# Moving the softmax shift rows: a VectorE block transpose and a trip through DRAM in place of a TensorE transpose and a ScalarE copy

**Trace summary.** One profiled execution on the slowest core, in us unless ns is written; L12 is line 12 of the kernel. 1 busy time (PEld: TensorE's weight loads), 2 busy tenths in 40 slices (PEclk: granted clock), 3 DMA queues, 4 the chain that ended last, 5 costly groups with the idle time before them and its releaser, 6 DMA issues. The chain is left out here.

```text
span 1050.0 us, 18247 instructions
## 1 busy us (share of the span) xinstructions
PE 898.7 (86%) x6150; PEld 332.7 (32%) x6150; DVE 880.4 (84%) x1658; ACT 728.5 (69%) x1379; POOL 607.2 (58%) x1110
## 2 busy tenths in 40 slices
PE   4289777889988899989988899989988899889957
PEld 2112222233333233333333333333333333333244
DVE  4998898889988899799988899789988899899224
ACT  2127787778867787678867787668867788778703
POOL 1104844786548844686548854686557855355642
PEclk9658999999999899999999999989999899999978
DMA  5310112011020112012020112011020011000000
GB/s 183 128 33 2 62 52 72 2 45 61 20 82 32 37 45 72 21 39 65 22 81 32 37 46 72 22 41 63 21 81 32 32 51 52 22 2 2 21 21 21
DMA packets 41918, 47.93 MB, mean 46 GB/s; under 512 B 3894, under 2 KB 34402, under 8 KB 41826
## 3 DMA queue, kind: packets, MB, share of 16 engines
q1 hardware_dynamic: 41826, 46.76, 13.9%
HBM read 29.45 MB, written 17.30 MB: 45 GB/s over the span
## 5 line engine op out<-in xcount | busy, mean ns | idle before, releaser
L777 DVE TENSOR_REDUCE row_max<-s 128x1 f32<-128x512 f32 x1024 | 650.2, 681 | 67.8 <-PE s L507 64.5
L647 ACT ACTIVATE probs<-st 128x512 f32<-128x512 f32 x1024 | 556.1, 598 | 126.1 <-PE st L495 122.0
L495 PE MATMUL st<-q_stack,k_stack 32*128 32x512 f16 x1024 | 285.4, 393 | 45.3 <-ACT probs L647 34.9
L518 PE MATMUL o_bank<-probs,v_sb 128*17 128x512 f32 x2048 | 276.4, 613 | 0.7 <-ACT o_sb L670 0.7
L507 PE MATMUL s<-k_stack,q_stack 32*128 32x512 f16 x1024 | 249.3, 399 | 23.2 <-DVE row_max L777 22.1
L495 PEld LDWEIGHTS st<-q_stack,k_stack 32*128 32x128 f16 x1024 | 72.5, 91 | 336.8 <-ACT probs L647 254.8
L1124 POOL TENSOR_TENSOR o_rms<-o_ms,minus_half 128x8 f32<-128x8 f32 x64 | 106.5, 1665 | 5.0
L1105 POOL TENSOR_SCALAR o_mul<-o_scaled,neg_lam 128x128 f32<-128x128 f32 x64 | 39.3, 615 | 106.1 <-DVE o_scaled L803 105.9
L1139 POOL TENSOR_TENSOR gT<-x1n,gT 114x512 f16<-114x512 f32 x48 | 55.6, 1158 | 77.5 <-ACT gT L710 77.5
L576 PE MATMUL d<-x2T,t 128*114 128x512 f16 x336 | 89.8, 390 | 6.3 <-DVE x2T L840 6.3
L507 PEld LDWEIGHTS s<-k_stack,q_stack 32*128 32x128 f16 x1024 | 61.6, 91 | 61.6 <-DVE row_max L777 59.1
(11 more groups left out here) (133 smaller groups left out, 1039.5 us busy)
## 6 DMA issues: line engine op xcount, KB each, us to landing
q_stack<-stack_q SPq DMA_DIRECT2D x64, 128.0 KB, 2.2
k_stack<-stack_k SPq DMA_DIRECT2D x64, 128.0 KB, 2.2
x_pre<-in_x SPq DMA_DIRECT2D x8, 512.0 KB, 4.0
stack_q<-parts SPq DMA_DIRECT2D x8, 512.0 KB, 2.8
stack_k<-parts SPq DMA_DIRECT2D x8, 512.0 KB, 3.2
q_stack<-max_rows SPq DMA_DIRECT2D x256, 2.0 KB
x_res<-in_x SPq DMA_DIRECT2D x8, 512.0 KB, 4.2
out<-x SPq DMA_DIRECT2D x8, 512.0 KB, 2.9
```

The lines of the kernel that those rows point to most:

```text
L495: pe.matmul(st_bank[j][:, :], k_stack[rows, q, chunk * P:chunk * P + P], q_stack[rows, q, :], start=True, stop=True).then_inc(st_ready, 1)
L518: mm = pe.matmul(o_bank[32 * slot:32 * slot + VD + 1, :], v_sb[:, b % 2, c, head, :], probs[:, q % 2, c, slot, :], start=(c == 0), stop=(c ...
L647: act.activation(probs[:, q % 2, chunk, 2 * pair + j, :], st_bank[j][:, :], ACT.Exp, scale=exp_unit).then_inc(exp_done, 1)
L777: dve.tensor_reduce(row_max[:, q % 2, m // 2, max_slot(m, j):max_slot(m, j) + 1], s_bank[S_BANKS[16 * q + 2 * m + j]][:, :], AX.X, ALU.max ...
```

**Old kernel.**

| what | value |
|---|---|
| median of 3 runs | 1051.96 us (1051.26 to 1055.15) |
| profiled execution, its own time | 1051.8 us |
| profiled execution, span of the profile | 1050.0 us |
| granted TensorE clock, mean | 0.948 of full speed |
| TensorE matmul busy | 898.7 us (86%) |
| VectorE busy | 880.4 us (84%) |
| ScalarE busy | 728.5 us (69%) |
| GpSimd busy | 607.2 us (58%) |
| `row_max` reductions, L777 | 1024, 681 ns each |
| exponentials, L647 | 1024, 598 ns each |
| `max_rows` copies, L679 | 64, 574 ns each |

**Task.**

```python
def attn(x):                               # x: layernorm of the input
    q, k = rope((x @ Wq.T).reshape(b, t, 32, 8)), rope((x @ Wk.T).reshape(b, t, 32, 8))
    v = (x @ Wv.T).reshape(b, t, 16, 16)
    p1 = softmax(q1 @ k1 * scale)          # q1, k1: even heads; q2, k2: odd heads
    p2 = softmax(q2 @ k2 * scale)
    o = p1 @ v - lam * (p2 @ v)
    o = o * rsqrt(mean(o * o) + eps) * gamma * (1 - LAMBDA_INIT)
    return o.reshape(b, t, 256) @ Wo.T
x = x + attn(layernorm(x))
y = layernorm(x)
x = x + (silu(y @ w1q.T) * (y @ w3q.T)) @ w2q.T
```

**Change tried.** The split maxima `max_parts` (128 tokens of each of four tiles x 8 columns of fp16) are transposed by VectorE in 32 by 32 blocks in slot 2. A DMA writes the result, 128 x 64 bytes, into the DRAM tensor `shift_rows`; SyncE waits for that write and issues eight DMAs, each of which gathers one 1,024-byte shift row out of 16 pieces of 64 bytes and puts it into `q_stack`. The `MT` jobs of TensorE, the ScalarE copies, `max_rows` and the fp16 identity are gone, and with them 8 of 46 jobs in the order that hands out the two dense PSUM banks.

```diff
@@ placement of jobs
 for _k in range(QUADS):
     _place(8 * _k + 1, "att", "OT", _k)
-    _place(8 * _k + 2, "att", "MT", _k)
@@ tensors
+        shift_rows = nc.dram_tensor("shift_rows", [2, P, 32], F16).ap()
-        identh = sb("identh", [P, P], F16)
-        max_rows = sb("max_rows", [8, 2, T], F16)
+        max_turned = sb("max_turned", [P, 2, 32], F16)
@@ SyncE
             def load_shift(b, q):
 
-                sp.wait_ge(mt_used, 8 * b + q + 1)
-                for slot in range(4):
-                    row = ROWS * slot + SHIFT_ROW
-                    sp.dma_start(q_stack[row:row + 2, q, :],
-                                 max_rows[2 * slot:2 * slot + 2, q % 2, :]).then_inc(shift_loaded[q % 2], 16)
+                sp.wait_ge(max_turn, 8 * b + q + 1)
+                sp.dma_start(shift_rows[q % 2], max_turned[:, q % 2, :]).then_inc(shift_written, 16)
+                sp.wait_ge(shift_written, 16 * (8 * b + q + 1))
+                rows = shift_rows[q % 2].rearrange("(a t s) r -> s t a r", a=4, t=NT)
+                for n in range(8):
+                    row = ROWS * (n // 2) + SHIFT_ROW + n % 2
+                    sp.dma_start(q_stack[row:row + 1, q, :].rearrange("x (t a r) -> x t a r", t=NT, a=4),
+                                 rows[n:n + 1]).then_inc(shift_loaded[q % 2], 16)
@@ TensorE
-                    pe.wait_ge(sem_q, 256 * b + 64 * (q // 2) + 64)
+                    pe.wait_ge(sem_q, 512 * b + 128 * (q // 2) + 128)
...
-                elif name == "MT":
-                    pe.wait_ge(max_split, 8 * b + n + 1)
-                    d16 = d[:, :].bitcast(F16)
-                    for t in range(NT):
-                        mm = pe.transpose(d16[0:8, t * P:t * P + P],
-                                          max_parts[:, t].rearrange("p s x -> p (s x)"), identh[:, :])
-                    mm.then_inc(mt_ready, 1)
@@ ScalarE
-            def copy_max_rows(b, q):
-                act.wait_ge(mt_ready, 8 * b + q + 1)
-                if q >= 2:
-                    act.wait_ge(shift_loaded[q % 2], 256 * b + 64 * (q // 2))
-                else:
-                    wait(act, shift_loaded[q % 2], 256 * b)
-                d16 = d_bank[BANK["MT", (q - 1) % 8]][:, :].bitcast(F16)
-                act.copy(max_rows[:, q % 2, :], d16[0:8, 0:T]).then_inc(mt_used, 1)
...
-                    if m == 3 and (att if k < 7 else pre):
-                        copy_max_rows(*job_batch("att", "MT", k, i))
@@ VectorE
             def split_max_high(b, q):
                 dve.wait_ge(s_used, 128 * b + 16 * q + 16)
-                wait(dve, mt_ready, 8 * b + q)
+                wait(dve, max_turn, 8 * b + q)
...
+            def turn_max(b, q):
+                dve.wait_ge(max_split, 8 * b + q + 1)
+                wait(dve, shift_written, 16 * (8 * b + q - 1))
+                dve.transpose(max_turned[:, q % 2, :], max_parts[:, :, :, :].rearrange("p t s x -> p (t s x)")).then_inc(max_turn, 1)
...
                         if m == 1:
                             split_max_low(b, q)
+                        if m == 2:
+                            turn_max(b, q)
```

More of the change, by code:

```diff
@@ L137, in job_batch, with next_quad @@
         return i - 2, k
-    if name == "OT":
-        return (i, k - 2) if k >= 2 else (i - 1, k + 6)
+    return (i, k - 2) if k >= 2 else (i - 1, k + 6)
+def next_quad(i, k):
     return (i, k + 1) if k < 7 else (i + 1, 0)
@@ L254, in build @@
         stack_loaded = [sem(f"stack_loaded{q}") for q in range(QUADS)]
+        shift_written = sem("shift_written")
         shift_loaded = [sem(f"shift_loaded{n}") for n in range(2)]
@@ L277, in build @@
         pv_done = sem("pv_done")
[L278 to L281, removed]
+        pre_ready, ot_ready, post_ready, down_ready = (
+            sem(n) for n in ("pre_ready", "ot_ready", "post_ready", "down_ready"))
+        pre_used, ot_used, post_used, down_used = (
+            sem(n) for n in ("pre_used", "ot_used", "post_used", "down_used"))
         exp_done = sem("exp_done")
@@ L290, in build @@
         max_split = sem("max_split")
+        max_turn = sem("max_turn")
         seen = sem("seen")
@@ L316, in job_used @@
                 return ot_used, 8 * b + n + 1
-            if name == "MT":
-                return mt_used, 8 * b + n + 1
             if name == "DN":
@@ L336, in runs @@
                 return down
-            if name == "OT":
-                return att if k >= 2 else post
-            return att if k < 7 else pre
+            return att if k >= 2 else post
         def job_bank(name, m, b):
@@ L477, in take_bank @@
                     return job_bank(name, n, b)
-                bank = BANK[name, n if name not in ("OT", "MT") else job_slot[name, n]]
+                bank = BANK[name, n if name != "OT" else job_slot[name, n]]
                 if bank in last_on_bank:
@@ L483, in take_bank @@
                 return d_bank[bank]
-            job_slot = {("OT", q): (q + 2) % 8 for q in range(8)} | {("MT", q): (q - 1) % 8 for q in range(8)}
+            job_slot = {("OT", q): (q + 2) % 8 for q in range(8)}
             def transposed_scores(b, q, m):
@@ L605, in _ @@
             pe.wait_ge(ld_w["ident"], 16)
-            pe.wait_ge(consts, 6)
+            pe.wait_ge(consts, 5)
             for c in range(EC):
@@ L625, in _ @@
                 scores(0, 0, m)
-            dense("MT", 0, 0)
             for m in range(SLOTS):
@@ L753, in _ @@
                 copy_raw(0, j)
-            act.wait_ge(consts, 6)
+            act.wait_ge(consts, 5)
             for n in range(CASTS):
@@ L761, in _ @@
                 copy_v(0, h)
-            copy_max_rows(0, 0)
             iteration(0, True, True, False, False)
@@ L866, in iteration @@
                     if att if k < 7 else pre:
-                        b, q = job_batch("att", "MT", k, i)
+                        b, q = next_quad(i, k)
                         if m == 0:
@@ L924, in _ @@
             dve.memset(abs_sums[:, 0:5], 0.0).then_inc(abs_done, 1)
-            dve.wait_ge(ld_w["ident"], 16)
-            dve.tensor_copy(identh[:, :], ident[:, :]).then_inc(consts, 1)
             dve.wait_ge(ld_x, 16)
@@ L1036, in _ @@
             split_max_low(0, 0)
+            turn_max(0, 0)
             for m in range(SLOTS):
@@ L1154, in iteration @@
                             g_low(i - 1, n)
-            pool.wait_ge(consts, 6)
+            pool.wait_ge(consts, 5)
             layer_norm(0, x_pre, x1n, 0)
```

**Estimate beforehand.** TensorE and VectorE were taken to share the limit (898.7 and 880.4 of 1050.0 us). Over 64 blocks, 40 x 0.4 - 24 x 0.2 = 11 us less, with some give-back through VectorE, gave 1043 us, range 1026 to 1066.

**Effect.** New time over old: 1.0129, so slower.

The kernel after takes 1064.74 us (median of 4 runs, 1062.73 to 1066.71), the kernel before beside it 1051.61 us: the ratio is 1.0129, with a 95% interval of 1.0099 to 1.0159. It is slower, and the forecast was faster.

What follows compares the result with a forecast made beforehand.

Steps and rivals of the forecast that it cites:

- The removed work lay on the path: In each block, removing the TensorE transposes and ScalarE copy was expected to gain 0.4 us net where engines set the pace.
- One small VectorE transpose at 0.24 us, some give-back through VectorE: Added in each block: one VectorE transpose, estimated at 0.24 us; some gain given back, VectorE being nearly as loaded as TensorE.
- Two hops that just fit: Shift rows, by write then eight reads, land at 515.3 us, needed at 515.70; short blocks may lose 0.2 us.
- The rival: Write and 64-byte reads take 1.5 us longer than summed, TensorE waits at most block starts: about 1066 us; slower's chance 0.32.

**Why the prediction was wrong.**

**The cause.** The change costs about 12 us (1.2%), from two parts: the way of the shift rows through nine issues (one write and eight reads) on one queue, and the VectorE turn, that is the transpose of the maxima. With the same data carried in six issues and all else as in the kernel after, the ratio to the kernel before fell from 1.0110 to 1.0049, the two timed side by side (6.4 us), and from 1.0129 to 1.0023 in earlier measurements made one after the other; with two reads more it rose to 1.0254. The turn alone, added to the kernel before, gave 1.0042 [1.0020, 1.0064] (4.4 us). The removal of the TensorE transposes and the ScalarE copies, which was to pay for both, gave nothing: 1.0013 [0.9990, 1.0037] with them out and nothing added.

**The removed work lay on the path, worth 0.4 us per block: wrong, and the step that failed.** The prediction took TensorE's 86% and VectorE's 84% over the whole span as a tie, and read idle time of ScalarE before its copy as time on the path. Read in one block, there is no tie: VectorE is busy for 13.03 of 13.20 us, TensorE for 12.69, ScalarE for 11.02. Without the transposes and the copy that block lasted 13.21 us. ScalarE's waits for the transposed scores (total us, times, longest us) in the kernel before and with the transposes and copies out:

```profile
ACT probs L647 <- PE st L495: 122.0, 167, 8.6
ACT probs L636 <- PE st L492: 196.0, 213, 22.5
```

In the kernel after they are 205.0 us. ScalarE had copied for 36.7 us and stood still for 51.9 us before the copies; roughly as much became waiting at the exponentials. A block didn't even get shorter where TensorE is the busier engine. Such a block in the kernel before and with the removal alone (stretch, its length, then busy us and number of instructions of PE, PEld, DVE, ACT and POOL, granted clock, DMA share, GB/s):

```profile
652.65:670.82 18.17, 16.04 (x134) 7.97 (x126) 14.73 (x34) 10.23 (x20) 9.13 (x20) 1.00 0.09 31
658.01:676.19 18.18, 15.84 (x130) 7.70 (x122) 14.75 (x33) 9.77 (x19) 9.10 (x20) 1.00 0.09 31
```

Only a few got shorter: six of attention alone by about 0.35 us each, and the first by 1.2 us.

**One small VectorE transpose at 0.24 us, some give-back through VectorE: the size was right, the weight wrong.** It takes 0.20 us. Most blocks lengthened by 0.10 us, in the kernel after and with the turn alone in the kernel before; the blocks of 18.17 us, where VectorE has 3.4 us to spare, didn't. Blocks of 14.03 us, in which TensorE is busy for 13.70 us and VectorE for 11.94 us, did, so busy times alone don't tell which blocks pay; why these do stays open. It should have been a term of most blocks, at about half its duration.

**Two hops that just fit: right as a sum, and not where the loss came from.** The prediction had the last row 8.2 us after the turn (2.1 for the write, which no row of the trace gave, seven issues of 0.56, 2.2 for the last read). Measured were 1.40 for the write, 0.635 from one read's issue to the next, and 1.87 us from the last issue to its landing, so about 7.8 us: the write and the landing were put too high, the issues too low, and the errors nearly cancel. In the blocks of 13.3 us TensorE needs the rows 8.7 us after the turn. The profile names them as what it waited for at only 7 block starts, all but one in stretches where no feed-forward work fills the blocks, and at that one it stood still for 0.39 us as in the kernel before. The Trainium skill, page "DMA: Bandwidth & Descriptors", section "Anatomy of one DMA — SWDGE (gpsimd) path", gives about 2 us of fixed cost for a DMA that GpSimd issues, mostly the write's receipt; SyncE issues the ones here, and for the small write the trace has 1.40 us, so the measurement decides.

**What stood behind them in the queue was left out.** In every timeline read here SyncE's issues follow one another in the order of the program. Late in a batch the load of the next batch's x comes behind the shift reads. The timeline of the kernel after in such a block:

```profile
649.69 5.08 SPq L395 DMA_DIRECT2D q_stack<-shift_rows  x8
654.81 0.44 SPq L385 DMA_DIRECT2D q_stack<-stack_q  x1
655.29 1.47 SPq L385 DMA_DIRECT2D k_stack<-stack_k  x1
656.80 0.43 SPq L357 DMA_DIRECT2D x_pre<-in_x  x1
...
660.99 0.75 DVE L796 BATCH_NORM_STATS2 stats<-x_pre 128x6 f32<-128x256 f32 x2 [0.58 <-DMA x_pre<-in_x]
```

The same load and its first use in the kernel before:

```profile
643.76 0.42 SPq L357 DMA_DIRECT2D x_pre<-in_x  x1
...
650.80 0.74 DVE L808 BATCH_NORM_STATS2 stats<-x_pre 128x6 f32<-128x256 f32 x2
```

The load is issued 656.80 - 648.18 = 8.6 us into the block (measured from VectorE's reciprocal, at 648.18 us) and before the change at 643.76 - 638.63 = 5.1 us; with six issues it is 650.87 - 645.02 = 5.9 us. It needs about 4 us, and VectorE stands still for 0.58 us, which it doesn't in the other two. This block took 14.79 us against 14.02 before and 14.11 with six issues. In the stretches at full clock nine issues cost 2.6 us more than six in one pair of profiles and 3.0 us in the other, and 2.4 and 3.0 us of it fall in blocks of this kind.

**The granted clock was left out.** The rest of the loss appears as a lower clock. The kernel after around one fall, in stretches of 3 us, with the columns as above (the granted clock is the third number from the right):

```profile
462.00:465.00 3.00, 3.00 (x32) 1.56 (x28) 2.96 (x7) 2.30 (x5) 2.84 (x3) 1.00 0.19 72
465.00:468.00 3.00, 2.23 (x19) 0.79 (x11) 3.00 (x7) 2.63 (x6) 2.54 (x6) 1.00 0.00 0
468.00:471.00 3.00, 2.19 (x12) 0.25 (x9) 2.96 (x8) 1.09 (x2) 2.54 (x5) 0.66 0.05 8
471.00:474.00 3.00, 2.32 (x16) 0.47 (x16) 2.20 (x8) 1.85 (x4) 2.62 (x5) 0.50 0.01 0
474.00:477.00 3.00, 3.00 (x17) 0.84 (x10) 1.88 (x4) 1.22 (x3) 2.61 (x6) 0.50 0.02 2
```

TensorE's busy time fell from 3.00 us to 2.23 of 3 while VectorE was full; then the clock went to 0.50, which is 1.2 of 2.4 GHz, and in the last stretch TensorE is the one that is busy throughout. The Trainium skill, page "TensorE: Matmul & The Clock Gate", section "Part 1: The HAM clock gate", says that the throttled state is the default and activity releases it; this trace agrees in direction. But the same block of the kernel before, with TensorE busy for 11.44 of its 13.43 us, kept the full clock, so less work of TensorE doesn't bring a fall each time. Over 31 runs of the kernel before a straight line gives 4.2 us more for each 0.01 of mean clock less. The mean clock was 0.9455 and 0.9477 in the runs of before, 0.943 with the turn alone, 0.938 with the jobs removed alone, 0.940 with all of the change and the route in six issues, 0.9335 for the kernel after and 0.924 with ten reads. So both taking work from TensorE and making it wait go with a lower clock. For the kernel after, (0.9477 - 0.9335) / 0.01 x 4.2 = 6 us of the 11.5 us that 1.0110 stands for are an estimate of the clock's share; 2.6 us of it, for 0.9396 - 0.9335, go with nine issues in place of six and, with the 3.0 us at full clock, make up most of their 6.4 us. It rests on a correlation, and the lines through the other kernels' runs are steeper, so it is rough.

**The rival.** The other side was forecast at 1066 us, by reads 1.5 us later than summed that stop TensorE in most blocks. The time came out at 1064.7 us and the range held it, but by luck and not by that way: the rows weren't later than summed, and TensorE rarely waited for them.

**What stays open.** Whether the late load of x alone would lower the clock wasn't tried, nor why clock falls come in some batches and not in others. That the removal lowers the clock rests on the runs with the transposes and copies out (0.938 against 0.9455). The kernel after with both put back as idle work (1.0058 [1.0028, 1.0088], mean clock 0.943, against 1.0110 [1.0075, 1.0145] and 1.0129) points the same way, but the intervals overlap.

**What to carry to other kernels.**

Before work is moved off one engine, take the busy times of single blocks in which the change acts: where one engine was busy for 13.0 of 13.2 us, what was taken from the others was worth nothing, while half of the 0.2 us put on it was paid. Count a DMA route in issues of its queue too, and look at what is issued behind it. In this kernel, with a mean granted clock of about 0.95, taking work from TensorE went with a lower clock (0.938), and the time was no shorter for it.

**What the runs showed of the hardware that I had not expected.**

A DMA of 16 pieces of 64 bytes from DRAM to one partition held the issuing queue for 0.594 us, and one began 0.635 us after the other; the write of 128 partitions x 64 bytes held it for 0.320 us, while the write of 32 partitions with a permuted target held it for 0.590 us and the read of four rows in one DMA for 0.520 us. So for these the time in the queue goes with the shape and the number of DMAs, and hardly with bytes (8, 2, 4 and 1 KB). The read landed 1.87 us after its issue (median; 1.75 to 2.40), the write of 8 KB after 1.40 us. A VectorE transpose of 128x32 fp16 took 0.201 us. And one kernel's own times spread by 9 us (1047.38 to 1056.32 us in 31 runs), and the longer ones tend to have the lower mean granted clock (0.938 to 0.954), on one core alone.
